# One program per engine for the stretch between two row loops, with taps and step caps moved

## The edit

For the three stretches that hold both rows, each engine gets one straight program `between`. It holds the end of the old loop, the stretch and the first two states (par 0 and 1 of the first turn) of the new loop, interleaved job by job, with PSUM banks of its own. The loop then begins at its second turn (`begun`). The stretches before the first loop and after the last state loop keep programs like those before.

- VectorE: each of the 12 taps of the convolution is an instruction of its own place, between additions to the stream, score maxima and normalizations. The norm of the next row moves from the additions of O to behind the first steps. The final additions of the old row's second half (`finalize`) are spread over the attention.
- The cap of the step (an add and a minimum, one instruction for each of 8 half tiles) leaves VectorE. ScalarE does it with an activation Relu ahead of Exp and Ln, so a half tile has three activations where it had two.
- The two input products of the next row at the end of the stretch (XO, ZO: one each for the x half and the gate half) go. The gate columns that are left (ZL) are made at the start of the next stretch, for two of the three rows; the x columns in the loop's own slots.
- N, four transpose jobs, becomes two; a gated product goes to `dt` in place of `xc`, so the new row's first taps need not wait for O.

```diff
-                def cap(i):
-                    ph.wait_mm(dve, steps[i])
-                    d = steps[i][1]
-                    dve.tensor_scalar(soft[:, i, :], ph.bank(steps[i]), chan[:, 1, d:d + 1], STEP_CAP,
-                                      ALU.add, ALU.min).then_inc(cap_ready, 1)
...
+                def softplus(i):
+                    d = steps[i][1]
+                    ph.wait_mm(act, steps[i])
+                    act.activation(soft[:, i, :], ph.bank(steps[i]), ACT.Relu, scale=-1.0, bias=cap_bias[:, d:d + 1]
+                                   ).then_inc(cap_ready, 1)
+                    act.wait_ge(cap_ready, b * CT * NH + i + 1)
+                    act.activation(soft[:, i, :], soft[:, i, :], ACT.Exp, scale=-1.0, bias=shift[:, 3:4]
+                                   ).then_inc(soft_exp, 1)
+                    act.wait_ge(soft_exp, b * CT * NH + i + 1)
+                    act.activation(soft[:, i, :], soft[:, i, :], ACT.Ln, bias=1.0).then_inc(soft_ready, 1)
...
# VectorE, the stretch with both rows
-                    add_to_stream("O", 0)
-                    norm_stats(ph, 1, xt, 0)
-                    if n_row is not None:
-                        norm_stats(ph, 0, xn_a, 0, n_row)
-                        norm_apply(ph, 1, xt, xn_c, xn_c_ready, 0)
-                    add_to_stream("O", 1)
...
-                    if b is not None:
-                        score_max(0)
-                        convolve(0)
-                    score_max(1)
-                    divide(0)
-                    if b is not None:
-                        convolve(1)
-                    divide(1)
-                    if b is not None:
-                        convolve(2)
-                        convolve(3)
+                    add_tile("O", 2)
+                    tap(0, 0)
+                    add_tile("O", 3)
+                    ph.wait_taken(dve, ("O", 3, 0))
+                    norm_stats(ph, 1, xt, 0)
+                    add_tile("O", 4)
+                    tap(0, 1)
...
+                    divide(0)
+                    tap(1, 2)
+                    tap(2, 0)
+                    divide(1)
+                    tap(2, 1)
+                    tap(2, 2)
+                    add_to_stream("V", 0)
+                    tap(3, 0)
+                    tap(3, 1)
+                    add_tile("V", 4)
+                    tap(3, 2)
+                    ph.wait_taken(dve, ("V", 3, 0))
+                    norm_stats(ph, 2, xt, 0)
+                    add_tile("V", 5)
+                    add_tile("V", 6)
+                    if r > 0:
+                        old.finalize(1, 2)
+                    add_tile("V", 7)
...
+                    opening_scan(2)
+                    opening_scan(3)
+                    route_weights(ph)
+                    new.scan(0)
+                    new.gate_product(s, 0)
+                    new.linear_product(s, 0, 0)
+                    new.accumulate(0, 0, 1, 2)
...
# TensorE, the stretch with both rows: its end
+                pe.wait_ge(scan_done, b * N * CT + (2 + SCAN_CREDIT))
+                if n_row is not None:
+                    do(ph, "TN", 0, 0)
+                do(ph, "C", 0, 0)
+                if n_row is not None:
+                    do(ph, "TN", 1, 0)
+                pe.wait_ge(dve_scaled, 3)
+                new.up(0, 0, 0, 0, 0)
...
+                new.first_transposes((0, 1))
...
+                new.up(0, 0, 0, 0, 1)
+                do(ph, "CT", 0, 0)
+                new.first_transposes((2, 3))
...
# the jobs before, and the loop's start before and after
-        next_jobs = both("TN") + [("XO", 0, 0), ("ZO", 0, 0)]
...
             for hf in range(2):
                 for par in range(2):
-                    body(hf, 0, par, par == 0)
+                    if not (begun and hf == 0):
+                        body(hf, 0, par, par == 0)
```

More of the change, by code:

```diff
@@ L9 @@
+from collections import namedtuple
 from contextlib import ExitStack
@@ new lines, in between @@
+            def between(ph):
+                r, b, n_row = ph.c_row, ph.a_row, ph.n_row
+                add_last, weigh_last, gate = loop(r, r - 1 if r > 0 else None, False)[0:3]
+                add_first, weigh_first = loop(b, r, False)[3:5]
+                add_last()
+                if r > 0:
+                    weigh_last()
+                for c in halves:
+                    gate(c)
+                for c in halves:
+                    norm_scale(1, r, c)
+                for c in halves:
+                    norm_scale(2, r, c)
+                norm_scale(3, r, 0)
+                step_input(ph, 0)
+                norm_scale(3, r, 1)
+                step_input(ph, 1)
+                pool.wait_ge(b_loaded[0], b * (2 * ITS) * 16 + 16)
+                first_product(b, 0)
+                if n_row is not None:
+                    norm_scale(0, n_row, 0)
+                step_input(ph, 2)
+                if n_row is not None:
+                    norm_scale(0, n_row, 1)
+                step_input(ph, 3)
+                first_product(b, 1)
+                step_input(ph, 4)
+                step_input(ph, 5)
+                first_product(b, 2)
+                for c in halves:
+                    last_product(b, c)
+                pool.wait_ge(b_loaded[1], b * 2 * ITS * 16 + 16)
+                state_product(b * N + 1, 1, 0)
+                state_product(b * N + 1, 1, 1)
+                add_first()
+                state_product(b * N + 1, 1, 2)
+                state_product(b * N + 1, 1, 3)
+                weigh_first()
@@ L836, in body, with gate @@
                         weigh(hf, it, par)
[L838 to L846, removed]
+                def gate(c):
+                    ph, cols = phase_after(b), slice(c * HALF, (c + 1) * HALF)
                     for d in range(CT // 2):
@@ L850, in loop @@
                         wait_apart(pool, gate_ready, b * CT * NH + c * CT + d + 1)
[L851 to L855, removed]
+                        pool.tensor_tensor(dt[:, d, cols], xc[:, d, cols], dt[:, d, cols], ALU.mult).then_inc(gated[0], 1)
+                if not run:
+                    return (lambda: add_evicted(1, ITS, 0), lambda: weigh(1, ITS, 0), gate,
+                            lambda: add_evicted(0, 0, 1), lambda: weigh(0, 0, 1))
+                if b is None:
+                    return
+                turns(pool, body, begun=b > 0)
+                if b == B - 1:
+                    add_evicted(1, ITS, 0)
+                    weigh(1, ITS, 0)
+                    for c in halves:
+                        gate(c)
+            over_rows(pool, phases, between, loop)
         @block.scalar
@@ L938, in first_tap @@
                         if d == 0:
[L940 removed]
+                            for count in gated:
+                                act.wait_ge(count, b * CT)
                     act.activation(xc[:, d, :], dtu[:, d, :], ACT.Identity, scale=conv_w[:, d, PAD:PAD + 1],
@@ new lines, in keep_probs, with keep_bc, sum_squares @@
+                def keep_probs(k, c):
+                    job = ("PT", k, c)
+                    ph.wait_mm(act, job)
+                    act.activation(probsT[0:KEYS, k, c * HALF:(c + 1) * HALF], ph.bank(job)[0:KEYS, :],
+                                   ACT.Copy).then_inc(act_freed, 1)
+                def keep_bc():
+                    ph.wait_mm(act, ("B", 0, 0))
+                    act.activation(bc_sb, ph.bank(("B", 0, 0))[:, 0:QUARTER], ACT.Copy).then_inc(act_freed, 1)
+                def sum_squares(c):
+                    for a in range(c * TH, (c + 1) * TH):
+                        act.wait_ge(x16_ready, r * TT + a + 1)
+                        act.activation(square[:, a, :], xc16[:, a, :], ACT.Square, accum_out=ssq[:, a:a + 1]
+                                       ).then_inc(ssq_ready, 1)
@@ L1102, in phases @@
-                if r is not None:
-                    for c in halves:
-                        ph.wait_mm(act, ("CT", 0, c))
-                        act.activation(rows[32:32 + E, c * HALF:(c + 1) * HALF], ph.bank(("CT", 0, c))[0:E, :],
-                                       ACT.Copy).then_inc(act_freed, 1)
-                if b is not None:
+                    act.preload_act_table_set("natural_log_exp_and_others")
+                    scale_weights()
+                    keep_bc()
+                    for c in halves:
+                        norm_row(1, c)
@@ new lines, in phases @@
+                    softplus(0)
+                    softplus(1)
+                    opening_decay(0)
+                    softplus(2)
+                    softplus(3)
+                    opening_decay(1)
+                    softplus(4)
+                    softplus(5)
+                    opening_decay(2)
+                    softplus(6)
+                    softplus(7)
+                    opening_decay(3)
+                    act.preload_act_table(ACT.Exp)
+                elif b is None:
```

(148 more changed lines are left out.)

801 lines of the change are left out of this document (442 added, 359 removed).

## What the kernel has to compute

```
x: 4 rows of 1024 tokens x 256                     # f32
# A: selective state-space layer (16 states, 512 channels)
xp, z = split(layernorm(x) @ W_in)
xc = silu(conv(xp))                                # 4 taps, causal
Bm, Cm = split(xc @ W_x);  dt = softplus(xc @ W_dt + b_dt)
h_t = exp(dt_t * A) * h_(t-1) + (dt_t * xc_t) * B_t
x = x + ((h_t . C_t + D * xc_t) * silu(z)) @ W_out
# C: cross attention over 154 keys
x = x + attention(layernorm(x), ctx)
# E: 8 experts, the best 2 of each token
x = x + moe(layernorm(x))                          # bf16 expert products, clipped gate
```

## Baseline

| | kernel before |
|---|---|
| median of the timed executions | 1556.6 us |
| the profiled execution: its time, its span | 1553.36 us, 1551.5 us |
| TensorE, matmuls | 1228.6 us busy, 79% |
| VectorE | 1344.7 us busy, 87% |
| ScalarE | 971.9 us busy, 63% |
| GpSimd | 946.7 us busy, 61% |
| mean granted TensorE clock | 0.908 |

### Profiler output for the unedited kernel

How to read it: one execution, slowest core, us unless ns; L and a number is a source line. 1 busy time by engine, 2 the same in 40 slices (tenths; PEclk the granted TensorE clock), 3 DMA queues, 4 the chain that set the end, 5 groups by cost and what they waited for, 6 DMA issues and landing times. The chain is left out here.

```text
span 1551.5 us, 22650 instructions
## 1 busy us (share of the span) xinstructions
PE 1228.6 (79%) x6072; PEld 866.5 (56%) x6134; DVE 1344.7 (87%) x1775; ACT 971.9 (63%) x1442; POOL 946.7 (61%) x521
## 2 busy tenths in 40 slices
PE   5878887779678888889778788888777777786897
PEld 3346664664555555676455555576344555575465
DVE  5579999887699999997699999978799999985687
ACT  5555554354687877735587878736577777732554
POOL 1469889414598989712579889731678989831000
PEclk9989998779699999988799999999889988898799
DMA  7112230501121312421112213331111112130111
GB/s 253 63 61 62 82 89 27 198 22 56 56 82 54 82 62 78 161 77 57 56 55 58 78 48 94 132 102 56 42 41 61 41 54 76 41 105 28 49 61 54
DMA packets 87883, 114.65 MB, mean 74 GB/s; under 512 B 9708, under 2 KB 62837, under 8 KB 87806
## 3 DMA queue, kind: packets, MB, share of 16 engines
q1 hardware_dynamic: 82652, 109.95, 22.5%
q10 hardware_dynamic: 5154, 3.78, 0.7%
HBM read 88.98 MB, written 24.73 MB: 73 GB/s over the span
## 5 line engine op out<-in xcount | busy, mean ns | idle before, releaser
L1576 DVE TENSOR_TENSOR_SCAN work<-ps,work 128x1024 f32<-128x1024 f32 x192 | 438.7, 2285 | 49.3 <-ACT ps L1125 40.4
L2082 PE MATMUL ps<-ident,work 128*128 128x128 f32 x1536 | 297.2, 315 | 170.5 <-DVE stage L1624 56.6
L1125 ACT ACTIVATE ps<-dt,a_neg 128x1024 f32<-128x1024 f32 x256 | 285.2, 1117 | 139.7 <-DVE work L1576 85.5
L2082 PEld LDWEIGHTS ps<-ident,work 128*128 128x128 f32 x1536 | 188.5, 157 | 300.0 <-DVE stage L1624 115.6
L803 POOL TENSOR_TENSOR work<-dtu,b_bc 128x1024 f32<-128x1024 f32 x124 | 289.8, 2366 | 52.1 <-PE ps L2082 51.1
L1624 DVE SCALAR_TENSOR_TENSOR stage<-ps,c_tok,stage 128x512 f32<-128x512 f32 x360 | 254.6, 733 | 6.3 <-PE ps L2082 4.7
L2104 PE MATMUL ps<-w,work 128*128 (+1 forms) x1024 | 247.4, 386 | 2.2 <-DVE work L1766 2.2
L2104 PEld LDWEIGHTS ps<-w,work 128*128 128x128 f32 x1024 | 194.3, 194 | 38.5 <-issue 3.7
L2054 PE MATMUL ps<-nfT,w 128*128 128x512 bf16 x450 | 150.8, 423 | 34.6 <-DVE work L1696 17.0
L822 POOL TENSOR_TENSOR stage<-stage,work 128x512 f32<-128x512 f32 x120 | 150.2, 1274 | 38.9 <-ACT work L1148 38.9
L803 POOL TENSOR_TENSOR work<-dtu,w_out 128x1024 f32<-128x1024 f32 x64 | 149.3, 2355 | 39.8 <-PE ps L2082 39.8
(11 more groups left out here) (184 smaller groups left out, 1929.8 us busy)
## 6 DMA issues: line engine op xcount, KB each, us to landing
b_bc<-b_rows SPq DMA_DIRECT2D x32, 512.0 KB, 4.4
w_out<-b_rows SPq DMA_DIRECT2D x32, 512.0 KB, 4.7
wbc<-combine_rows SPq DMA_DIRECT2D x64, 256.0 KB, 4.0
work<-z_rows SPq DMA_DIRECT2D x8, 1024.0 KB, 7.3
dtu<-conv_rows SPq DMA_DIRECT2D x12, 512.0 KB, 6.3
conv_rows<-mix SPq DMA_DIRECT2D x20, 256.0 KB, 2.7
z_rows<-mix SPq DMA_DIRECT2D x18, 256.0 KB, 2.8
stage<-in_x SPq DMA_DIRECT2D x8, 512.0 KB, 5.3
```

Source lines behind the costliest of these rows:

```text
L1125: act.activation(decay_in(d, alone, opening), dt[:, d, :], ACT.Exp, scale=a_neg[:, bass.ds(it * 2 + (d * N + hf * (N // 2) + par), 1)]).th ...
L1576: dve.tensor_tensor_scan(h, decays, h, 0.0, ALU.mult, ALU.add).then_inc(scan_done, 1)
L2082: mm = pe.transpose(ps[:, a % HT_BANKS, d * P:(d + 1) * P], slot(par, d)[:, a * P:(a + 1) * P], ident[:, :])
```

## Forecast, written ahead of the run

VectorE was taken to bound the loops; in the stretches VectorE and TensorE wait for each other in turn. Savings of 16 (caps), 12 (start of states) and 12 (taps) sum to 40 us, giving 1516 us, range 1485 to 1546.

## Measured

Change in run time: -2.4%.

The new kernel takes 1516.2 us (median of four, 1511.9 to 1520.4) against 1557.2 us for the kernel before (median of four, 1547.9 to 1557.8): a ratio of 0.9758, interval 0.9719 to 0.9797, so 38 us faster, give or take 6. The two medians are 40.9 us apart; the 38 us go by the ratio.

What follows compares the result with a forecast made beforehand.

Steps and rivals of the forecast that it cites:

- taps now lie there: 4 us a stretch, 12 in all: In the three stretches: taps placed where the additions of V waited 5.2 us and of O 2.2 us save 12 us.
- The caps: In the three stretches: 8 caps of about 0.7 us each leave VectorE per stretch, 24 in all, saving 16 us.
- the third activation in ScalarE's chain: Each half tile's chain to its step has three activations in a row, giving back part of the 16 us; no size given.
- The start of the next row's states: Opening scan's 7.7 us decay wait shrinks with both input products gone and two states interleaved: 4 us a stretch, 12 in all.
- The loops stay as they are: In the loops VectorE sets the time, busy 214.90 of 220 us in one; the change leaves them unchanged.
- The other side: Fixed order makes VectorE and ScalarE wait for TensorE, opening scans 2 us later each: 1575 us; slower by over 1%: 0.06.

## Looking back

### Why the total was right and one of its steps was not

The forecast was 1516 us from 1557, as a sum of three terms in the stretches between the loops: 16 us for 24 caps taken off VectorE, 12 us for taps that fill the waits of the additions of V and O (the attention's last product and the output product of layer A), and 12 us for a shorter wait at the start of the next row's first states. Measured were 1516.2 us, a ratio of 0.9758 (0.9719 to 0.9797).

**The main cause is the new order of VectorE's taps, which keeps TensorE fed through the attention.** With the taps alone put back in their four groups the new kernel took 1543.5 us, 25 us more by the ratio, where the whole change gained 38. In the kernel before, TensorE waited 3.9 us for the second half's probabilities, behind two groups of taps on VectorE. Then its granted clock was 0.50 for 10 us, and 16 products of V took 7.03 us; in the new kernel there is no such wait, and they take 3.70 us. With one division put ahead of one group of taps and nothing else changed, the kernel before had the 3.72 us too, and became 8 us faster (1545.3 us). The size is known less well than the cause. Between a row's last scan and the next row's first, where the taps lie, the change gained 19.7 us in the three stretches together, all of it idle time of VectorE. The grouped taps cost 28.2 us there, 18.5 us in which TensorE is idle and 9.7 us in which it is busy for longer; one of their waits, 4.1 us in the first stretch, is for a PSUM bank that the new order hands on by an addition behind six taps. What the rest of the new order did there (the norm of the next row moved out, two transpose jobs in place of four, banks of its own) wasn't undone by itself.

**The step that failed is the term "taps now lie there: 4 us a stretch, 12 in all".** By the runs it was too small: the part of the stretches in which the taps lie gained 19.7 us, and the groups put back cost 25. And its reason was wrong. It took VectorE's wait of 5.2 us for the products of V as a gap to be filled with other work. That wait was the end of a circle: VectorE's taps kept TensorE waiting, TensorE came back at half its clock, and VectorE then waited for it. With the one division put ahead, the wait of 5.2 us was gone from the first stretch though no tap had been put into it. And where the old order met a better clock in another trace, so that the 16 products took 4.68 us, the additions behind them waited only 1.0 us. Spread taps don't fill the wait, they take away its cause. The forecast read the clock only as the mean of a stretch, 0.83 to 0.88, in which the 0.50 doesn't show.

**The caps: 16 us forecast, 10 to 18 us measured.** Put back in the new kernel they cost 10 us, give or take 9 (1526.7 us). Moved alone in the kernel before, all 32 of them, they brought 18 us (1533.1 us, interval 10 to 26), and a better clock in the first stretch of the traced execution may be part of that. The forecast that the third activation in ScalarE's chain gives part of it back holds: the waits of VectorE's steps for the logarithm at the end of that chain rose from 12.7 to 26.2 us. And a cost stood in no term: VectorE's busy time fell by 12.7 us, though its 32 caps had taken 23.7 us, as the normalization of the experts' input now collides with GpSimd and grew by 9.3 us. The intervals of the two prices overlap, so it isn't shown that the caps are worth less in the new order. Nor is it shown that the terms overlap: 25 us for the taps, 10 for the caps and 7 for the input products make 42 where the whole change gained 38, but the intervals of the three are wider than that difference.

**The start of the next row's states: 12 us forecast, 4 us for each of three stretches; the part that was tested came out at two stretches.** Only the first two stretches had the two input products ahead of the decay. Without them the kernel before took 5.2 and 5.3 us less from the last opening scan to the next state's first, nothing in the third, and 7 us in all (1545.6 us, interval 3 to 10). In the new kernel that span is 4.5 and 4.6 us shorter in the first two stretches and 3.3 us longer in the third; the routing weights now lie in it in all three, and with them put back to their early place it is 4.6, 4.6 and 2.6 us, and nothing was lost in all (1512.4 us). From the first opening scan to the third state the change gained 18.1 us in the traces, over three stretches; in the kernel before, the caps moved alone gained 13.7 us there and the input products left out 9.1 us. So no gain of the interleaving shows beside these two, though it wasn't undone by itself.

**The loops stay as they are** held: from the third state's first scan to the row's last, 218.3, 218.3 and 219.3 us before, 218.8, 218.3 and 222.0 after. **The other side**, a fixed order that turns the gain into new waits, was possible: the grouped taps in the new bank plan are such an order, and need 262.6 us from the last scans to the opening scans of the three stretches, where the kernel before needed 254.2 us. The time given for it, 1575 us, doesn't follow from its parts: twelve opening scans later by 2 us each would alone make 1581. In the same way 24 caps at the 0.73 us of the trace are 17.5 us and not 16. That the sum met the result to within a microsecond is chance: a term that was too small and had a wrong reason, one that counts a stretch too many, and a collision that none held.

### What to carry to other kernels

Before you fill an engine's wait, ask what made the engine that it waits for late, and look at TensorE's clock in windows of a few microseconds around it: half the clock right behind a gap means that the gap has to go, not to be filled. In a fixed program per engine the cheapest change can be a single move: short work that others wait for (here a division of 1 us) goes ahead of long work that nobody waits for yet (here taps of 3.9 us). Undo one part at a time in the new kernel, and do it alone in the old one too: a part put back into an order that was made without it can cost more than it had brought. Here the grouped taps made that part of the stretches 8.4 us longer than it had been in the old kernel.

### What the runs showed of the hardware

Where TensorE's clock falls isn't the same from one execution to the next. Sixteen executions of the kernel before took from 1546.3 us, at a mean granted clock of 0.920, to 1558.9 us, at 0.903. A wait doesn't always bring the clock down either. In three traces TensorE waited 2.60 or 2.61 us ahead of the transposes of the second half's probabilities: in the kernel before (second stretch) and in the one without the two input products (second stretch) the 16 products of V after it took 7.03 and 7.04 us, and in the one with only the caps moved to ScalarE (first stretch) 3.62 us. The kernel without the two input products runs the same instructions as the kernel before up to the end of the first stretch's attention, and yet its additions of V waited 1.0 us there, where the kernel before had 5.2 us; in the second stretch they waited 5.4 and 5.5 us. So one stretch, from the last scan to the opening scan, differs by 4 to 5 us where the order is the same (86.5 and 81.9 us), and the price of a part should be read from three stretches and several runs.

VectorE and GpSimd stand in each other's way, and the new order brought this about in a new place. VectorE's normalization of the experts' input and GpSimd's products after it in the new kernel:

```profile
357.64 4.76 DVE L1623 SCALAR_TENSOR_TENSOR work<-xc,rstd,norm_w 128x256 bf16<-128x256 bf16 x4
357.80 1.44 POOL L807 TENSOR_TENSOR dtu<-dt,xc 128x512 f32<-128x512 f32 x1 [1.80 <-DVE dt L1579]
359.38 2.35 POOL L884 TENSOR_TENSOR work<-dtu,b_bc 128x1024 f32<-128x1024 f32 x1
```

and in the kernel before:

```profile
360.73 1.66 DVE L1437 SCALAR_TENSOR_TENSOR work<-xc,rstd,norm_w 128x256 bf16<-128x256 bf16 x4
```

Four instructions took 4.76 us with GpSimd's products beside them and 1.66 us without. In the whole span this group grew from 16.4 to 25.7 us, and TensorE's waits for it from 10.5 to 15.5 us. All kernels with the new order have it (25.6 to 25.7 us), and those in the old order stay at 16.3 to 16.4 us, little above 32 times the median of 0.48 us. The Trainium skill's page "SBUF — State Buffer", section "Who interferes with whom", says that a VectorE instruction with two inputs in SBUF contends with a GpSimd instruction that reads SBUF, that the ports they share are an exclusive lock, and that the order of issue decides which of the two is blocked. The trace agrees: in the new kernel the longest single one took 2.6 us, where the median is 0.48 us and GpSimd's product 2.35 us. What the kernel would gain without the collision wasn't tried.
